# Message layers of a graph network: a step's output product moved one block later, and the queues of ScalarE, GpSimd and VectorE reordered around it

## The chip, the cores and the metric

The kernel runs on the 8 cores of one Trainium2 chip, each core on 16 of the 128 graphs, with no traffic between cores. The metric is the device time of the slowest core, in microseconds, the median over the runs. TensorE is called PE, VectorE DVE, ScalarE ACT, GpSimd POOL and SyncE SP, as in the profile.

## The reference

Four layers follow one another, each `x = layernorm(x + layer(x, adj))`, on `x` of 128 graphs by 64 nodes by 128 features. The layer that the change touches is this one, run twice (l = 0, 1):

```
ai = h @ wi.T ; aj = h @ wj.T
m  = relu(ai[:, :, None, :] + aj[:, None, :, :] + b1)
h  = h + sum_j adj[i, j] * (m @ w2.T + b2)
```

Layer 2 has the same pair sum `relu(hi[i] + hj[j] + b1)`, a product, a layernorm per pair and a sum over j weighted by `adj`; its message part goes through the same functions (the phase `l2b` below). Layer 1 is attention over pairs, layer 3 a normalised adjacency product. The kernel takes the sum over j ahead of the product with `w2`, so that a step needs one small output product.

## The kernel before

A **step** is two graphs (a unit of 128 rows). There are 24 steps: 0 to 7 and 8 to 15 are the two rounds of layer 0, 16 to 23 the message part of layer 2. Layer 1, the first part of layer 2 and its moments stand between steps 15 and 16. A step has 8 tiles (block k = 0 to 3, half b = 0 or 1) of 128 by 1024.

For each tile PE spreads a row of `ai` over PSUM (`near_spread`, L412, two matmuls), and DVE takes the maximum with `-aj` into SBUF (`near_form`, L608). PE then weighs a block's two tiles with the adjacency and adds them up in the bank `near_sums` (`near_weigh`, L459, 16 matmuls of 512 columns a step). Steps 3 to 13 and 19 to 21 rotate three PSUM bank pairs (`near_ring`); steps 6 to 13 and 19 to 21 also leave one tile a step, (3, 1), to ACT and POOL: ACT copies it out of PSUM (L424), POOL adds (L434), ACT rectifies (L444). It is called the side tile below, it is spread second in the step, and DVE has 7 forms in such a step.

The queues are written out by hand; each engine runs its own in order, and semaphores join them:

- **PE**, `near_pe(s, k)`, in the ring: two spreads, then a block of weighing (k = 0, 1: blocks 2, 3 of step s-1; k = 2, 3: blocks 0, 1 of step s), then small products. At k = 1 these are `near_project(s + 2)` (L374, L376) and `near_output(s - 2)` (L482); at k = 3 a transpose (`near_turn`, L360) and `near_gather(s - 1)` (L474, L476). Outside the ring the second spread follows the weighing. Small products all write the one bank `misc`: `near_t` is its first quarter, `near_p` the rest.
- **ACT**, a step: `near_copy_side` (L424), `near_act_sums` (L559: four copies of the step's sums), `near_act_out` (L571: the output of step s-2 out of `near_t`), `near_act_in` (L533, L538, L539: the projections out of `near_p`, then the windows, L551), `near_act_turn` (L444 rectify, L566, L526). In steps 14 and 15 ACT also does the first linear products of layer 1: `stage` (L782) stands behind `near_act_out` of step 14, and the third linear copy (L827, `p`) behind that of step 15.
- **POOL**, `near_pool(s)`: the add of the side tile (L434), the base of step s-2 (L686, L690; three operations in steps 8 to 15, four in layer 2), the selection of step s-1 (L643, L646), the join of step s-2 (L671: base + output into `x`), the split of step s+2 into three bf16 parts (L631 to L637, five operations). SP sends the parts to the rows from which PE spreads (L734).
- **DVE**: a step's forms in order, and after k = 2 the moments of step s-2 (`near_stats`, L616), which wait for the join.

Of the kernel before, what the change touches and what calls it, by code (L numbers as in the profile page):

```python
# [28 lines left out]
NU = GB // 2  # L29
# [7 lines left out]
NEAR_L0 = 2 * NU  # L37
NEAR = 3 * NU
# [144 lines left out]
def program(nc, out, x_nodes, x_feats, adj_cross, adj_diag, adj_nodes_d, adj_rows_d,  # L183
# [12 lines left out]
    with ctx:  # L196
# [147 lines left out]
        def near_weights(s):  # L344
            return ((w[:, W1A, :], w[:, W1B, :], w[:, W2G, :]) if l2b(s) else
                    (w[:, WI0, :], w[:, WJ0, :], w[:, W2T0, :]) if s < NU else
                    (w[:, WI1, :], w[:, WJ1, :], w[:, W2T1, :]))
# [131 lines left out]

        def near_output(pe, s):  # L480
            pe.wait_ge(near["rt_out"], s + 1)
            nc.tensor.matmul(near_t, rt_sb[:, s % 2, :], near_weights(s)[2], start=True, stop=True) \  # L482
                .then_inc(near["o_filled"], 1)

        def near_pe(pe, s, k):
            first, last = (NEAR_L0, NEAR) if l2b(s) else (0, NEAR_L0)
            early = s == NEAR_L0
            one, two = 8 * s + 2 * k, 8 * s + 2 * k + 1
            if early and k == 3:
                near_spread(pe, s + 1, two + 1)  # L490
            elif not early and (s, k) != (NEAR_L0 + 1, 0):
                near_spread(pe, s, one)
            elif early and k == 2:
                near_spread(pe, s, one + 2)
                l2_mean(pe, NG * TILES - 1)
                near_spread(pe, s, two + 2)
            if near_ring(s):
                near_spread(pe, s, two)
            if k >= 2:
                near_weigh(pe, s, k - 2)  # L500
            elif s > first:
                near_weigh(pe, s - 1, k + 2)
            if not early and not near_ring(s):
                near_spread(pe, s, two)
            if k == 1 and s + 2 < last:
                near_project(pe, s + 2)
            if k == 1 and s - 2 >= first:
                near_output(pe, s - 2)
            if k == 3 and s > first:
                if s == 1:  # L510
                    pe.wait_ge(loaded["ident"], 16)
                    pe.wait_ge(loaded["w1"], 16)
                if NU <= s + 3 < NEAR_L0:
                    near_turn(pe, s + 3)
                near_gather(pe, s - 1)
# [58 lines left out]
        def near_act_sums(act, s):  # L574
            if s - 1 >= (NEAR_L0 if l2b(s) else 0):
                near_copy_r(act, s - 1)

        def near_act_out(act, s):
            if s - 2 >= (NEAR_L0 if l2b(s) else 0):
                near_copy_o(act, s - 2)  # L580

        def near_act_in(act, s):
            last = NEAR if l2b(s) else NEAR_L0
            if s + 2 < last:
                near_copy_ac(act, s + 2)
            if s + 3 < last:
                near_window(act, s + 3)
# [51 lines left out]
        def near_select(g_eng, s):  # L639

            g_eng.wait_ge(near["r_out"], s + 1)
            after(g_eng, near["rt_filled"], s - 1)
            nc.gpsimd.tensor_tensor(r_half[:, :, :], r_sb[:, 0:2, :], r_sb[:, 2:4, :], ALU.add) \  # L643
                .then_inc(near["selected"], 1)
            g_eng.wait_ge(near["selected"], 2 * s + 1)
            nc.gpsimd.tensor_tensor(r_own[:, s % 2, :], r_half[:, 0, :], r_half[:, 1, :], ALU.add) \  # L646
                .then_inc(near["selected"], 1)
# [69 lines left out]
        def near_pool(g_eng, s):  # L717
            first, last = (NEAR_L0, NEAR) if l2b(s) else (0, NEAR_L0)
            near_add(g_eng, s)
            if s - 2 >= first:  # L720
                near_base(g_eng, s - 2)
            if s - 1 >= first:
                near_select(g_eng, s - 1)
            if s - 2 >= first:
                near_join(g_eng, nc.gpsimd, s - 2)
            if s + 2 < last:
                near_split(g_eng, s + 2)

        def near_flatten(eng, s, part, signal):

# [592 lines left out]
        def _(v):  # L1323
# [10 lines left out]
            for s in range(NEAR_L0):  # L1334
                for k in range(4):
                    for b in range(2):
                        near_form(s, k, b, v)
                    if k == 2 and s - 2 >= NU:
                        near_stats(v, s - 2)
                    if (s, k) == (1, 1):  # L1340
                        v.wait_ge(loaded["nodes"], 16)
                        nc.vector.tensor_reduce(node[:, :, SUM_ADJ], adj_nodes[:, :, :], AX.X, ALU.add) \
                            .then_inc(sum_adj_ready, 1)
                    if (s, k) == (2, 1):
                        prepare_w2(v)
                    if (s, k) == (3, 1):
                        v.wait_ge(dinv_steps, 2)
                        nc.vector.reciprocal(node[:, :, DINV], degree[:, :]).then_inc(dinv_steps, 1)
                    if (s, k) == (NU + GU + 1, 3):
                        norm_var(v, 0, 0)  # L1350
                    if (s, k) == (NU + GU + 2, 1):
                        norm_rstd(v, 0, 0)
# [41 lines left out]
            for s in range(NEAR_L0, NEAR):  # L1394
                for k in range(4):
                    for b in range(2):
                        near_form(s, k, b, v)
                    if (s, k) == (NEAR_L0, 3):
                        l2_invert(v, 1, 0)
                        l2_invert(v, 1, 1)  # L1400
                    if s == NEAR_L0 + 1 and k < 2:
                        l2_invert(v, 1, 2 + k)
                    if k == 2 and s - 2 >= NEAR_L0:
                        near_stats(v, s - 2)
                    if (s, k) == (NEAR_L0 + GU + 1, 3):
                        norm_var(v, 2, 0)
                    if (s, k) == (NEAR_L0 + GU + 2, 1):
                        norm_rstd(v, 2, 0)
                    if (s, k) == (NEAR - 1, 3):
                        norm_var(v, 2, 1)  # L1410
# [24 lines left out]
        def _(act):  # L1435
# [13 lines left out]
            for s in range(NEAR_L0):  # L1449
                if s == NU + GU + 2:  # L1450
                    norm_std(act, 0, 0)
                near_copy_side(act, s)
                if s == NU + GU + 3:
                    l1_lin_act(act, 0, 2)
                near_act_sums(act, s)
                near_act_out(act, s)
                near_act_in(act, s)
                if s == 2:
                    act.wait_ge(sum_adj_ready, 1)
                    nc.scalar.activation(degree[:, :], node[:, :, SUM_ADJ], ACT.Copy, bias=1.0 + 1e-6) \  # L1460
                        .then_inc(dinv_steps, 1)
                    act.wait_ge(dinv_steps, 1)
                    act.wait_ge(built, 7)
                    nc.scalar.activation(degree[:, :], degree[:, :], ACT.Sqrt).then_inc(dinv_steps, 1)
                    act.wait_ge(b2c_filled, 1)
                    nc.scalar.copy(cols[:, C_B2C:C_B2C + 1], proj[:, 0:1]).then_inc(b2c_out, 1)
                if s == NU + GU + 2:
                    stage(act, 0, 0, xs1, l1["staged"])
                    l1_lin_act(act, 0, 0)
                if s == NU + GU + 3:  # L1470
                    l1_lin_act(act, 0, 3)
                near_act_turn(act, s)
                if s == NU + GU + 2:
                    l1_lin_act(act, 0, 1)
                if s == NU + GU + 3:
                    l1_lin_act(act, 0, 4)
# [75 lines left out]
            for s in range(NEAR_L0, NEAR):  # L1552
                if s == NEAR_L0 + GU + 2:
                    norm_std(act, 2, 0)
                near_copy_side(act, s)
                if s == NEAR - 1:
                    l3_copy(act, 0)
                near_act_sums(act, s)
                near_act_out(act, s)
                if s == NEAR_L0 + 1:  # L1560
                    near_copy_ac(act, s + 2)
                    copy_blocks(act, l2, 1, proj)
                    near_window(act, s + 3)
                else:
                    near_act_in(act, s)
                if s == NEAR_L0 + 2:
                    l2_sum_act(act, 1, proj)
                near_act_turn(act, s)
                if s == NEAR_L0 + GU + 2:
                    l3_stage_act(act, 0)  # L1570
# [186 lines left out]
```

## Time and profile before

| what | value |
|---|---|
| median of 3 runs | 491.17 us (488.83 to 492.24) |
| the profiled execution: its own time | 489.58 us |
| its span (core 2, the slowest) | 487.7 us; the other cores 481.3 to 484.1 us |
| busy: PE, DVE, ACT, POOL | 432.1, 393.3, 250.8, 220.1 us |
| the chain that ended last, by engine | PE 52%, DVE 27%, issue 9%, ACT 5%, POOL 4%, DMA 2% |
| steps 0 to 15; steps 16 to 23 | 13 to 166 us; 394 to 473 us of the span |

Times in the rows are microseconds from the span's start. A timeline row gives start, duration, engine, line, operation, tiles, the count of instructions that the row merges, and in brackets the idle time of the engine before it with what ended it. Rows that are merged overlap a little, since engines pipeline: forms of DVE last 1.22 us but start 1.13 us apart.

### The profile page before, as it was taken

Reading aid. Unit: us, or ns where it says so; the run is one execution under the profiler, and the core shown is the slowest. Engines: PE = TensorE matmul, PEld = TensorE weight load, DVE = VectorE, ACT = ScalarE, POOL = GpSimd, SP = SyncE. Lnnn points to the kernel's source line nnn. Section 1 sums busy time; section 2 is a strip of 40 time slices with the busy share of each in tenths; the row PEclk is TensorE's granted clock in tenths of the full one; section 3 lists DMA queues with packets and bytes.
Section 4 is the critical chain, followed back from the end, with each engine's and each line's share of the span. In section 5 each row is a group of like instructions: output and inputs, shape, how many; then the busy total and the mean of one; then the engine's idle time right before and its main releaser. Section 6 shows DMA issues by size and latency. Waiting matters only on the chain.

```text
span 487.7 us, 7142 instructions; the slowest of 8 cores (481.3 to 487.7 us)
## 1 busy us (share of the span) xinstructions
PE 432.1 (89%) x2578; PEld 158.1 (32%) x2578; DVE 393.3 (81%) x404; ACT 250.8 (51%) x458; POOL 220.1 (45%) x312
## 2 busy tenths in 40 slices
PE   3787999999988799689899989999999998998882
PEld 2223333323322242133233423333343322432342
DVE  5799998998998889769889372778555379999886
ACT  3124335556534357567586577766767542453323
POOL 1343889878772677947002000001004015699451
PEclk9999999999999979879899999999999999999995
DMA  3730000000000000000000000000000000000001
GB/s 99 211 112 9 10 15 12 9 18 9 13 14 1 0 1 2 0 1 1 0 0 1 0 0 2 0 0 2 0 1 8 8 5 10 13 9 15 4 0 44
DMA packets 12490, 8.06 MB, mean 17 GB/s; under 512 B 10272, under 2 KB 11296, under 8 KB 12456
## 3 DMA queue, kind: packets, MB, share of 16 engines
q1 hardware_dynamic: 11672, 6.20, 4.9%
q0 software_dynamic: 352, 1.08, 0.7%
q8 instruction: 21, 0.34, 0.3%
q10 hardware_dynamic: 432, 0.33, 0.3%
q14 instruction: 13, 0.11, 0.1%
HBM read 4.72 MB, written 0.52 MB: 11 GB/s over the span
## 4 chain that ended last, share of the span: by engine, by line
PE 52%; DVE 27%; issue 9%; ACT 5%; POOL 4%; DMA 2%; DVEq 0%; ACTq 0%; POOLq 0%
PE wide L1079 21%; DVE pairs L608 20%; PE sums_b L459 6%; PE wide L412 4%; PE side L1098 3%; PE sums_b L1098 3%; POOL pool_tile L876 3%; PE side L893 2%; PE sums_b L893 2%; PE misc L376 2%; ACT pool_tile L1086 2%; DVE pairs L1044 1%; DMA rows<-in_row_pack 1%; DVE pairs L864 1%; PE misc L374 1%
## 5 line engine op out<-in xcount | busy, mean ns | idle before, releaser
L608 DVE TENSOR_TENSOR pairs<-wide,c_neg 128x1024 f32<-128x1024 f32 x141 | 165.6, 1214 | 13.0 <-PE wide L412 12.0
L1079 PE MATMUL wide<-pairs,w 128*128 128x512 f32 x256 | 122.6, 613 | 2.3 <-ACT pool_tile L1086 2.3
L1044 DVE TENSOR_TENSOR pairs<-p,q 128x2048 f32<-128x2048 f32 (+1 forms) x33 | 76.2, 2324 | 37.4 <-PE wide L1079 26.4
L459 PE MATMUL sums_b<-pairs,windows 128*32 128x512 f32 x768 | 102.3, 606 | 0.9 <-DVE pairs L608 0.7
L1086 ACT ACTIVATE pool_tile<-wide,cols 128x1024 f32<-128x1024 f32 x64 | 70.9, 1114 | 39.4 <-PE wide L1079 38.8
L412 PE MATMUL wide<-spread,sel 64*128 64x512 bf16 x296 | 56.2, 392 | 21.5 <-DVE pairs L608 16.4
L1079 PEld LDWEIGHTS wide<-pairs,w 128*128 128x128 f32 x256 | 45.2, 190 | 71.0 <-issue 65.9
L608 DVE TENSOR_TENSOR pairs<-side,c_neg 128x1024 f32<-128x1024 f32 x40 | 48.7, 1217 | 15.4 <-PE side L412 15.4
L559 ACT ACTIVATE r_sb<-sums_b,block_of 128x128 f32<-128x128 f32 x92 | 26.2, 368 | 54.6 <-PE sums_b L459 54.6
L876 POOL TENSOR_TENSOR pool_tile<-p,q 128x2048 f32<-128x2048 f32 x11 | 39.7, 3623 | 11.7 <-PE sums_b L893 6.6
L864 DVE TENSOR_TENSOR pairs<-p,wide 128x2048 f32<-128x2048 f32 x19 | 42.3, 2278 | 1.0 <-ACT wide L834 1.0
L412 PEld LDWEIGHTS wide<-spread,sel 64*128 64x128 bf16 x296 | 13.7, 93 | 84.4 <-DVE pairs L608 55.5
L1121 POOL TENSOR_TENSOR weights<-inv_rows,adj_rows 128x512 f32<-128x512 f32 x2 | 2.6, 1284 | 84.2 <-DVE inv_rows L1115 84.2
L631 POOL TENSOR_TENSOR a_full<-a_sb,rows 128x128 f32<-128x128 f32 x23 | 14.4, 625 | 55.3 <-ACT a_sb L533 55.2
L566 ACT COPY rt_sb<-misc 128x128 f32<-128x128 f32 x24 | 6.4, 266 | 60.4 <-PE misc L476 60.4
L643 POOL TENSOR_TENSOR r_half<-r_sb 128x256 f32<-128x256 f32 x23 | 16.9, 733 | 41.0 <-issue 28.9
L1062 ACT ACTIVATE pairs<-pairs 128x2048 f32<-128x2048 f32 x16 | 30.4, 1902 | 2.5 <-DVE pairs L1044 2.5
L434 POOL TENSOR_TENSOR pool_tile<-pool_tile,c_pos 128x1024 f32<-128x1024 f32 x11 | 26.0, 2368 | 10.0 <-ACT pool_tile L424 9.9
L459 PEld LDWEIGHTS sums_b<-pairs,windows 128*32 128x32 f32 x768 | 15.3, 108 | 28.9 <-issue 24.9
L881 ACT ACTIVATE pool_tile<-pool_tile 128x2048 f32<-128x2048 f32 x11 | 21.0, 1907 | 3.3 <-POOL pool_tile L876 3.2
L686 POOL TENSOR_SCALAR f_sums<-rows,node 128x128 f32<-128x128 f32 x32 | 19.1, 603 | 0.6
L1098 PE MATMUL side<-pool_tile,window_mean 128*32 128x512 f32 x128 | 17.3, 614 | 2.1 <-ACT pool_tile L1086 2.0
(199 smaller groups left out, 568.2 us busy)
## 6 DMA issues: line engine op xcount, KB each, us to landing
spread<-parts SPq DMA_DIRECT2D x142, 16.0 KB
w<-in_mats SPq DMA_DIRECT2D x1, 768.0 KB, 10.2
rows<-in_row_pack SPq DMA_DIRECT2D x1, 640.0 KB, 8.2
adj_rows<-in_adj_rows_d POOLq DMA_DIRECT2D x1, 512.0 KB, 4.2
adj_loops<-in_adj_diag POOLq DMA_DIRECT2D x1, 512.0 KB, 5.4
x<-in_x_nodes SPq DMA_DIRECT2D x1, 512.0 KB, 9.4
x_t<-in_x_feats SPq DMA_DIRECT2D x1, 384.0 KB, 7.5
adj_blocks<-in_adj_cross SPq DMA_DIRECT2D x1, 320.0 KB, 5.5
```

The lines of the kernel that those rows point to most:

```text
L412: m = nc.tensor.matmul(near_bank(n)[:, h * CH:(h + 1) * CH], sel[of_half, b, :], spread[of_half, s % 2, k * CH:(k + 1) * CH], start=True, ...
L434: nc.gpsimd.tensor_tensor(at, at, c_pos[:, s % 4].unsqueeze(2).to_broadcast([P, 2, 4, D]), ALU.add) \
L459: m = nc.tensor.matmul(near_sums[32 * q:32 * q + 32, :], windows[:, s % 4, q, 32 * k:32 * k + 32], pairs[:, pairs_slot(s, k), at * CH:(at ...
L559: m = nc.scalar.activation(r_sb[:, e, :], near_sums[:, e * D:(e + 1) * D], ACT.Copy, scale=block_of[:, e:e + 1])
L608: nc.vector.tensor_tensor(pairs[:, pairs_slot(s, k), b * 2 * CH:(b + 1) * 2 * CH].rearrange("p (h i d) -> p h i d", h=2, d=D), near_bank(n ...
L864: nc.vector.tensor_tensor(tile_out(forms[:, form_slot("l1", g, n), :]), a, c, ALU.max).then_inc(l1["formed"], 1)
L876: nc.gpsimd.tensor_tensor(tile_out(pool_tile[:, m % 2, :]), a, c, ALU.subtract).then_inc(l1["pooled"], 1)
L1044: nc.vector.tensor_tensor(out_of[:, rows_of], a[:, rows_of], c[:, rows_of], ALU.add) \
L1062: nc.scalar.activation(slot, slot, ACT.Relu).then_inc(l2["relued"], 1)
L1079: m = nc.tensor.matmul(wide[h][:, c * CH:(c + 1) * CH], w[:, W2C, :], forms[:, form_slot("l2", tile), (2 * h + c) * CH:(2 * h + c + 1) * C ...
L1086: nc.scalar.activation(squares[:, tile % 2, h, :], wide[h][:, :], ACT.Square, bias=cols[:, C_B2C:C_B2C + 1]) \
L1098: m = nc.tensor.matmul(scores[g][32 * q:32 * q + 32, :], window_mean[:, 31 - t:63 - t], squares[:, tile % 2, q // 2, (q % 2) * CH:(q % 2 + ...
```

## The change

`near_output(s - 2)` leaves block k = 1 for block k = 2, behind the weighing of that block, and gets one more wait: for ACT's copies of the projection that went before it. ACT takes `near_act_in` ahead of `near_act_out`, in both loops over steps. POOL takes the split of step s+2 ahead of the join of step s-2. DVE takes the moments of step s-2 after k = 3 rather than k = 2.

```diff
@@ near_output
             pe.wait_ge(near["rt_out"], s + 1)
+            pe.wait_ge(near["c_out"], min(s + 5, NEAR if l2b(s) else NEAR_L0))
             nc.tensor.matmul(near_t, rt_sb[:, s % 2, :], near_weights(s)[2], start=True, stop=True) \
@@ near_pe
-            if k == 1 and s - 2 >= first:
+            if k == 2 and s - 2 >= first:
                 near_output(pe, s - 2)
@@ near_pool
+            if s + 2 < last:
+                near_split(g_eng, s + 2)
             if s - 2 >= first:
                 near_join(g_eng, nc.gpsimd, s - 2)
-            if s + 2 < last:
-                near_split(g_eng, s + 2)
@@ vector, both loops (NU, and NEAR_L0)
-                    if k == 2 and s - 2 >= NU:
+                    if k == 3 and s - 2 >= NU:
                         near_stats(v, s - 2)
@@ scalar, steps 0 to 15
                 near_act_sums(act, s)
+                near_act_in(act, s)
                 near_act_out(act, s)
-                near_act_in(act, s)
@@ scalar, steps 16 to 23
                 near_act_sums(act, s)
-                near_act_out(act, s)
                 if s == NEAR_L0 + 1:
                     ...
                 else:
                     near_act_in(act, s)
+                near_act_out(act, s)
```

## Rows read from the trace of the kernel before

**Rows 1.** Waits of DVE, 73 to 143 us: total, times, longest.
```profile
DVE pairs L608 <- PE wide L412: 3.2, 5, 0.6
DVE pairs L608 <- PE side L412: 1.9, 3, 0.6
```
**Rows 2.** Waits of DVE, 417 to 449 us.
```profile
DVE pairs L608 <- PE wide L412: 1.7, 3, 0.6
DVE pairs L608 <- PE side L412: 0.6, 1, 0.6
```
**Rows 3.** Chain that ended last, 104 to 112 us: start, us, what.
```profile
104.83 3.49 DVE pairs L608 x3
...
108.36 0.39 PE wide L412 x2
108.75 1.00 PE sums_b L459 x8
...
110.61 0.22 PE misc L482 x2
110.83 0.34 PE side L412 x2
```
**Rows 4.** Timeline of step 10, output product and the spreads behind it.
```profile
110.45 0.39 PE L482 MATMUL misc<-w,rt_sb 128*128 128x128 f32 x2
...
110.77 0.39 PE L412 MATMUL side<-spread,sel 64*128 64x512 bf16 x2
...
112.30 0.39 PE L412 MATMUL wide<-spread,sel 64*128 64x512 bf16 x2
```
**Rows 5.** Timeline of step 10, ACT's last copy of the projection.
```profile
111.46 0.40 ACT L539 COPY c_pos<-misc 128x256 f32<-128x256 f32 x1
```
**Rows 6.** Timeline of step 10, POOL's queue and the moments on DVE.
```profile
113.01 0.46 POOL L671 TENSOR_TENSOR x<-f_sums,o_sb 128x128 f32<-128x128 f32 x1
...
114.60 0.28 DVE L616 BATCH_NORM_STATS2 halves<-x 128x6 f32<-128x128 f32 x1
...
115.27 0.43 POOL L637 TENSOR_TENSOR parts<-a_rest,parts 128x128 bf16<-128x128 f32 x1
```
**Rows 7.** Timeline of step 14, output product, staging and turn of layer 1.
```profile
145.61 0.49 PE L482 MATMUL misc<-w,rt_sb 128*128 128x128 f32 x2
...
147.63 1.65 ACT L782 ACTIVATE xs<-x,node 128x128 f32<-128x128 f32 x4 [0.91 <-DVE node L769]
...
147.71 0.39 PE L412 MATMUL wide<-spread,sel 64*128 64x512 bf16 x2
...
149.43 0.63 PE L791 MATMUL side<-ident,xs 128*128 128x128 f32 x4 [1.33 <-ACT xs L782]
...
150.42 2.54 DVE L608 TENSOR_TENSOR pairs<-wide,c_neg 128x1024 f32<-128x1024 f32 x2 [0.35 <-PE wide L412]
```
**Rows 8.** Timeline of step 15, ACT's third linear copy and PE's fourth product.
```profile
159.08 0.69 ACT L827 ACTIVATE p<-side,cols 128x512 f32<-128x512 f32 x1 [0.28 <-PE side L796]
...
160.29 0.39 PE L412 MATMUL wide<-spread,sel 64*128 64x512 bf16 x2
...
160.61 1.13 PE L796 MATMUL side<-hn,w 128*128 128x512 f32 x2
```
**Rows 9.** Timeline of step 21, the join and the moments.
```profile
446.08 0.46 POOL L671 TENSOR_TENSOR x<-f_sums,o_sb 128x128 f32<-128x128 f32 x1
...
447.23 0.28 DVE L616 BATCH_NORM_STATS2 halves<-x 128x6 f32<-128x128 f32 x1
```
**Rows 10.** Timeline, DVE's wait for the last step's sums.
```profile
471.48 0.35 DVE L653 TENSOR_SCALAR r_own<-sums_b,block_of 128x128 f32<-128x128 f32 x1 [1.03 <-PE sums_b L459]
```
**Rows 11.** Windows: us, busy of PE, PEld, DVE, ACT, POOL, then PE's granted clock.
```profile
145.00:150.00 5.00, 3.45 (x26) 1.20 (x22) 4.97 (x8) 2.94 (x9) 3.04 (x6) 1.00 0.00 0
165.00:170.00 5.00, 2.66 (x22) 0.61 (x18) 4.36 (x2) 2.00 (x6) 3.60 (x7) 0.97 0.00 0
170.00:176.00 6.00, 5.82 (x24) 2.26 (x24) 4.72 (x4) 2.08 (x2) 6.00 (x2) 0.50 0.00 0
```

## What the change will do, predicted blind

> **What bounds the kernel now.** I read the slices of busy time first, to find the two stretches of message steps in which DVE and PE are both near full; then DVE's waits there; then the chain of waits through one step; then the timeline of single steps. DVE is the pace of these stretches: a form starts 1.13 us after the one before, and only once per step does it stand still. Between 73 and 143 us it waits for PE's spreads eight times, 5.1 us together, 0.6 us at most [rows 1]: once in each of the steps 6 to 13, those with 7 forms. From 417 to 449 us there are four such waits, 2.3 us [rows 2]: steps 18 to 21. In steps 3 to 5, with 8 forms, there is none. The chain shows where a wait comes from: forms, a spread, the weighing of a block, the projections, the output product (0.22 us of the chain), the next spread (0.34), and again forms [rows 3]. So the output product stands on the loop that sets a step, and it need not: its result is used later.
>
> **The output product leaves block 1.** From its start to that of the spread behind it PE needs 110.77 - 110.45 = 0.32 us [rows 4]. I take 0.32 off each of the eleven waits of the steps with a side tile; the chain's 0.22 and the product's whole 0.39 are the bounds. In block 2 it runs behind the weighing; the spread that stands there now starts at 112.30 [rows 4], and comes no later than now, as all before it is 0.32 earlier. DVE, which then is 0.32 earlier too, wants that tile two forms after the first: 111.20 would be the first's start (the spread of 110.77 plus some 0.43), so 111.20 - 0.32 + 2 x 1.13 = 113.14, and the spread ends at 112.69. Cost nothing, with 0.45 to spare. In steps 0 to 5 DVE is not waiting, so nothing is gained there.
>
> **The added wait.** What it waits for, ACT's last copy of the projection, ends at 111.46 + 0.40 = 111.86 [rows 5]; PE is through the weighing by 112.30. Both follow the weighing of block 3. Counted from there, PE comes 0.32 earlier after the change, at 111.98, and the copy some 0.16 earlier, at 111.70, since the output copy no longer stands ahead of it (an estimate: its 0.27 less the overlap of neighbouring copies). That leaves 111.98 - 111.70 = 0.28 us spare: cost nothing, bounds 0 and some 0.3 a step. Queued behind the wait are block 3's spreads; DVE waits for those.
>
> **ACT's order.** In most steps the output copy now comes behind the windows, stands until the product is there, and delays the rectifying by about 1 us, which has a block and a half to spare. Two steps differ. In step 14 the staging of layer 1 is queued behind this copy. Its first copy started at 147.63, as soon as DVE had the normalisation [rows 7]. Now the product comes behind the second spread of block 2, at 147.71 + 0.32 = 148.03, takes 0.49 [rows 7], the copy 0.27: staging at about 148.80, **1.17 us later**. PE already stood 1.33 us for it, with the next spread queued behind its turn, and DVE already stood 0.35 for that spread [rows 7]; nothing covers the delay. In step 15 the copy `p` (159.08) is queued the same way, and PE's fourth linear product waits for it, ahead of the spreads of block 3 [rows 8]. The first product of block 1 now leaves 0.32 earlier, the second spread of block 2 comes at 159.97 instead of 160.29, the output product at 160.29; + 0.49 + 0.27 = 161.05, where `p` starts; + 0.69 = 161.74 for a product that started at 160.61 [rows 8]: **1.13 later**. Sum +2.3; bounds 0.8 each (should DVE's 0.35 be regained) and 1.5 each.
>
> **POOL's order and the moments.** The split takes 115.70 - 113.47 = 2.23 us (from the join's end to that of its last operation) [rows 6]. It comes that much earlier, to no one's gain, as no spread waits for its parts in these steps. The join ends that much later: 113.47 + 2.23 = 115.70 in step 10 [rows 6]. The moments wait for it. One block later, DVE is there a form after the place where they stood: 114.60 + 1.13 = 115.73 [rows 6], less what the step gained. So the cover of a whole block is used up exactly, and what DVE gains in steps 10 to 13 it waits for POOL. POOL's own start hangs on the side tile's spread, which comes behind the moved product and so gains only with the step before. Steps 6 to 8 keep 3 x 0.32 = **-0.96**; of steps 9 to 13, as a step that POOL held is followed by one that it did not, I take one gain, **-0.32** (bounds 0 and five, -1.6). Steps 14 and 15 have no split, and DVE waits for PE there anyway.
>
> In layer 2 the base has one operation more. Step 21: join's end 446.54 + 2.23 = 448.77, DVE there at 447.23 + 1.13 = 448.36 [rows 9]: 0.41 late before anything is gained. Steps 19 and 20 repeat the pattern. So gains of steps 18 to 20 vanish, DVE leaves step 19 some 0.4 late, PE spreads the side tile of step 21 that much later, POOL's add and join follow, and step 21 ends 0.4 + 0.4 = **+0.8** (bounds: POOL in time, four gains, -1.3; twice, +1.6). The last steps have no split. In step 23 the moments go behind the last form, into the 1.03 us in which DVE waits for the sums [rows 10]; PE's last weighing comes **-0.2** earlier. SP's sends only start earlier.
>
> **Sum.** -0.96 - 0.32 + 2.3 + 0.8 - 0.2 = **+1.6 us**. On the profiled execution's own 489.58 that is 491.2. This execution lies 1.6 under the median of the three, so on the median I forecast 491.17 + 1.6 = **492.8 us**.
>
> **The clock.** In 145 to 150 us PE was busy 3.45 of 5 us with the clock granted in full, 2.4 GHz [rows 11]. Ahead of the one drop near by, PE was busy 2.66 of 5 us, and from 170 to 176 us it was granted 0.50, 1.2 GHz, though busy 5.82 of 6 [rows 11]. The wait in step 14 grows from 1.33 to 2.5 us. The Trainium skill (TensorE: Matmul & The Clock Gate, What's actually happening) says that the array's clock follows how busy it has lately been and is halved when it idles. By that rule the longer wait could cost the clock in step 14; by the row of 145 to 150 it holds; I take the row, and the other as a rival.
>
> **Rivals.**
> 1. The clock falls in step 14 (slower). A drop like that of 170 to 176 us [rows 11], 6 us at half level, takes 3 us of PE's work, and PE is what steps 14 and 15 wait for: +1.6 + 3.0 = +4.6, 495.8 on the median; it decides as soon as the clock is under 1 anywhere from 150 to 166 us. Against it: one longer wait, with full work on both sides.
> 2. POOL is in time, since its operations start a little earlier than I count, or DVE's forms come later. Then all eleven waits and step 18's give 0.32: -3.8, with steps 14 and 15 and the end -3.8 + 2.3 - 0.2 = -1.7: 489.5. For it: in step 10 the two meet within 0.03 us; against it: layer 2's 0.41.
> 3. The added wait holds PE, as ACT's copies end later than 0.28 allows. Then the spread of block 3 is late, and the loop keeps its length: the -1.28 of layer 0 is gone, and layer 2 loses some 0.3 a step more: +2.3 + 0.8 + 0.9 - 0.2 = +3.8, 495.0.
> 4. The whole gain without any of the losses, -4.0, 487.2, would need staging not to wait for the copy ahead of it; ACT's order excludes it. No chance of its own.
>
> **How the numbers follow.** Forecast 0.60, clock 0.12, POOL in time 0.18, the added wait 0.10. Bounds of the forecast: low -3.1 (eight times 0.39) + 1.6 - 1.3 - 0.2 = -3.0; high -0.66 (three times 0.22) + 3.0 + 1.6 = +3.9, and to +5 with the rivals. Range 488.3 to 496.3. A change under 1%, 4.9 us, cannot be told from none here. Faster by more needs gains that no term gives: 0.04. Slower by more: half of the clock's case, a third of the added wait's and a tail of the forecast: 0.13. Within: 0.83.
>
> **What would show it.** Right: DVE's waits for PE at 0.3 instead of 0.6 in steps 6 to 8; waits of DVE's moments for POOL's join from step 10 on, about 0.3 in layer 0 and up to 1 in layer 2; PE's turn of layer 1 standing 2.5 instead of 1.33 us; ACT's `p` starting some 2 us later against PE's third product. Wrong: the output product waiting for ACT in block 2; waits of 0.6 that stay; a clock under 1 between 150 and 166 us; moments that never wait; a staging that starts ahead of the output copy.

## The result, and the profile after

The changed kernel takes 492.12 us (median of 22 runs), the kernel before 489.32 us over as many: the ratio is 1.006, 95% interval 1.004 to 1.0081. So it is slower by 2.9 us (2.0 to 4.0). A few runs of both kernels in which the cores of one die ran far slower are left out of the ratio. The profiled execution took 493.56 us; its slowest core, core 0, has a span of 491.4 us.

The table sets the stretches of a run side by side. Each is the time between two instructions of DVE or ACT, so it can be read off any core: step 2's preparation of weights is from the first reduction (L1212) to the reciprocal at L1348; steps 3 to 14 go on to the reciprocal of the normalisation in step 14 (L767); the handover goes on to layer 1's first form (L864); steps 16 to 22 run from ACT's last standard deviations of layer 2 (L1106) to the reciprocal in step 22 (L767); the end runs to DVE's last instruction. Lines are those of before. The values are those of cores on which PE's clock does not fall in the stretch; the last two columns count the cores out of 8 on which it does fall, and are taken up below.

| kernel | step 2 | steps 3 to 14 | handover | steps 16 to 22 | end | falls in step 2 | falls in step 14 |
|---|---|---|---|---|---|---|---|
| before | 11.65 | 97.40 | 18.41 | 55.45 | 31.54 | 1 | 0 |
| after | 11.98 | 96.90 | 20.70 | 56.91 | 31.21 | 4 | 0 |
| after, profiled again (e9) | 11.97 | 96.90 | 20.71 | 56.91 | 31.20 | 5 | 5 |
| e1: POOL's order of before | 11.15 | 95.74 | 20.71 | 54.68 | 31.21 | 2 | 6 |
| e2: product of steps 14, 15 back | 11.98 | 96.92 | 18.41 | 56.92 | 31.21 | 5 | 0 |
| e3: e1 and e2 | 11.15 | 95.74 | 18.41 | 54.68 | 31.22 | 3 | 0 |
| e4: before, with POOL's and DVE's new order | 11.98 | 97.56 | 18.41 | 56.59 | 31.36 | 5 | 0 |
| e5: moments a block later still | 11.98 | 95.16 | 20.57 | 54.51 | 31.47 | 4 | 3 |
| e6: e3, moments after k = 2 | 11.15 | 95.62 | 18.41 | 54.76 | 31.50 | 2 | 0 |
| e7: e3, product issued twice | 11.14 | 96.20 | 18.64 | 54.71 | 31.55 | 0 | 0 |
| e8: POOL's old order in step 2 alone | 11.14 | 96.91 | 20.70 | 56.92 | 31.21 | 1 | 6 |
| e10: product of step 14 alone back | 11.98 | 96.93 | 19.62 | 56.91 | 31.21 | 3 | 0 |

After against before, the stretches give +0.33 - 0.50 + 2.29 + 1.46 - 0.33 = +3.25 us, beside the measured 2.9. Whole runs agree: the shortest span of any core is 480.2 us in 58 runs of before and 483.6 us in 22 of after, 3.4 us apart. The slowest core, which is the time, adds to this what a falling clock costs it.

Layer 1 and the rest of layer 2, between handover and step 16, are not in the table. No edit touches the work there, and a core takes 225.7 to 232.4 us for it, by how far its clock falls. Three cores of one execution of before show it (stretch; us, busy of PE, PEld, DVE, ACT, POOL; PE's granted clock), cores 7, 0 and 2:

```profile
165.82:391.53 225.71, 210.34 (x1066) 75.49 (x1064) 164.44 (x123) 150.14 (x156) 61.91 (x34) 1.00 0.01 2
...
165.17:392.79 227.62, 214.24 (x1066) 76.62 (x1064) 164.58 (x123) 149.95 (x157) 61.91 (x34) 0.98 0.01 2
...
165.64:397.90 232.26, 218.87 (x1066) 77.88 (x1065) 165.15 (x123) 149.93 (x157) 62.92 (x34) 0.96 0.01 2
```

In the first profile of after four cores take 226.2 or 226.3 us there and four 230.6 to 230.8.

What follows reads the stretches one by one in the profile of after. Line numbers from 483 on are one higher than before, as the added wait is a line.

**The product in its own block.** PE's timeline of step 6 (start, duration, engine, line, operation, tiles), with one of ACT's rows:

```profile
77.85 0.61 PE L376 MATMUL misc<-w,xt_near 128*128 128x128 f32 x4
78.39 0.61 PE L412 MATMUL wide<-spread,sel 64*128 64x512 bf16 x4
...
79.10 0.41 ACT L540 COPY c_pos<-misc 128x256 f32<-128x256 f32 x1
...
79.95 0.49 PE L483 MATMUL misc<-w,rt_sb 128*128 128x128 f32 x2
...
80.37 0.39 PE L412 MATMUL side<-spread,sel 64*128 64x512 bf16 x2
```

Before, the product stood between the two; PE's row ahead of those of [rows 4], step 10 of before:

```profile
110.00 0.61 PE L376 MATMUL misc<-w,xt_near 128*128 128x128 f32 x4
```

The projections now go straight into the spreads, 0.54 us from start to start, and the output product starts with the end of the weighing of block 2. The copy it now waits for ended at 79.51, before the product's start at 79.95. But by itself the product holds PE 80.37 - 79.95 = 0.42 us, against 0.32 in block 1 [rows 4]. From these projections to the spread it was 110.77 - 110.00 = 0.77 us, and is 0.54: the way to the spread is 0.23 shorter, not 0.32, as the projections themselves hold the spread off for longer (0.54) than they held off the product (0.45). The period of steps 6 to 9, from projection to projection, went from 8.64 to 8.42 us on every core. So a step gained 0.22 us, not 0.32.

**DVE's waits.** Two tables of after, the first for 73 to 146 us (steps 6 to 13), the second for 417 to 455 us (steps 18 to 21): total, times, longest.

```profile
DVE pairs L609 <- PE wide L412: 2.0, 8, 0.4
DVE halves L617 <- POOL x L672: 1.0, 2, 0.6
DVE pairs L609 <- PE side L412: 0.7, 3, 0.4
```

```profile
DVE halves L617 <- POOL x L672: 2.0, 2, 1.0
DVE pairs L609 <- PE wide L412: 1.0, 3, 0.4
DVE pairs L609 <- PE side L412: 0.4, 1, 0.4
```

Against [rows 1, 2], with stretches 3 and 6 us longer, the waits for PE fall from 5.1 to 2.7 us and from 2.3 to 1.4 us, and a new line stands among them: the moments wait for POOL's join, 1.0 us and 2.0 us.

**POOL on the chain.** The chain that ended last, 105 to 118 us of after (start, us, what):

```profile
105.28 0.42 PE misc L483 x2
...
108.68 1.02 ACT pool_tile L424
...
109.77 2.37 POOL pool_tile L434
...
115.03 0.41 POOL a_full L632
...
117.21 0.47 POOL x L672
...
117.70 0.06 DVE halves L617
```

Before, this stretch of the chain went through DVE's forms and PE [rows 3], and POOL was not in it. Now it leaves PE behind the products of block 3 for ACT's copies, the side tile's the last of them, runs down POOL's whole queue, with the split inside (L632 on), and comes out at the join and the moments. From the add's start to the join's end POOL works without a gap of more than 0.31 us: 117.68 - 109.77 = 7.91 us of a step of 8.6. In layer 2, with one operation more, the same string is 8.6 us.

**Steps 14 and 15.** Timeline of after around the two copies that ACT queues behind the output copy:

```profile
149.97 0.49 PE L483 MATMUL misc<-w,rt_sb 128*128 128x128 f32 x2
150.49 0.27 ACT L572 COPY o_sb<-misc 128x128 f32<-128x128 f32 x1 [1.99 <-PE misc L483]
150.66 1.65 ACT L783 ACTIVATE xs<-x,node 128x128 f32<-128x128 f32 x4
...
152.45 0.63 PE L792 MATMUL side<-ident,xs 128*128 128x128 f32 x4 [1.99 <-ACT xs L783]
...
153.44 2.54 DVE L609 TENSOR_TENSOR pairs<-wide,c_neg 128x1024 f32<-128x1024 f32 x2 [1.63 <-PE wide L412]
...
163.93 0.27 ACT L572 COPY o_sb<-misc 128x128 f32<-128x128 f32 x1 [2.26 <-PE misc L483]
164.09 0.69 ACT L828 ACTIVATE p<-side,cols 128x512 f32<-128x512 f32 x1
164.84 1.12 PE L797 MATMUL side<-hn,w 128*128 128x512 f32 x2 [0.94 <-ACT p L828]
```

The staging starts as the output copy lets it, 150.66, though the normalisation was there more than a microsecond earlier; PE stands 1.99 us for it, DVE 1.63. In step 15 `p` starts behind the copy, and PE's fourth product behind `p`. Compare [rows 7, 8]: 1.33 and 0.35 us in step 14, and a fourth product that waited for nothing.

**Step 2, where nothing was expected.** Timeline of after, DVE's last four instructions of the weight preparation and two rows of POOL's split beside them:

```profile
39.76 0.43 DVE L1218 TENSOR_SCALAR w<-w,w_mean 128x128 f32<-128x128 f32 x1
40.11 0.49 DVE L1219 TENSOR_SCALAR rows<-rows,w_mean 128x128 f32<-128x128 f32 x1
40.63 0.53 DVE L1222 TENSOR_TENSOR w<-w,rows 128x128 f32<-128x128 f32 x1
41.09 0.51 DVE L1223 TENSOR_TENSOR rows<-rows 128x128 f32<-128x128 f32 x1
...
40.06 0.46 POOL L633 TENSOR_TENSOR parts<-a_sb,rows 128x128 bf16<-128x128 f32 x1
...
40.98 0.47 POOL L636 TENSOR_TENSOR parts<-a_full,parts 128x128 bf16<-128x128 f32 x1
```

All four start 0.03 to 0.11 us behind an operation of POOL (those at 39.65 and 40.60 are not shown). Before, POOL's join and split ran beside them too, and the four took 0.43, 0.49, 0.44 and 0.28 us. The last two rows of the meeting, in the kernel before:

```profile
40.21 0.28 DVE L1222 TENSOR_TENSOR rows<-rows 128x128 f32<-128x128 f32 x1
...
40.22 0.56 POOL L634 TENSOR_TENSOR a_rest<-a_full,parts 128x128 f32<-128x128 f32 x1
```

There DVE came 0.01 us ahead of POOL, and it is POOL's operation that is long (0.56; in after the same one takes 0.42). Step 2 grew by 0.33 us.

### The profile page after: what moved, and what is told of

Same layout as the page of the kernel before. It is cut to its first block, busy times and chain, and to the rows that moved or that the text cites. A ratio compares the mean times of both kernels' runs of the same rounds, so it can differ in the third digit from the quotient of the medians.

```text
span 491.4 us, 7166 instructions; the slowest of 8 cores (483.9 to 491.4 us)
## 1 busy us (share of the span) xinstructions
PE 436.3 (89%) x2578; PEld 158.0 (32%) x2578; DVE 394.8 (80%) x404; ACT 252.6 (51%) x458; POOL 220.2 (45%) x312
## 3 DMA queue, kind: packets, MB, share of 16 engines
q0 software_dynamic: 352, 1.08, 0.7%
## 4 chain that ended last, share of the span: by engine, by line
PE 56%; DVE 20%; POOL 10%; ACT 6%; issue 5%; DMA 2%; ACTq 0%; POOLq 0%; DVEq 0%
PE wide L1080 21%; DVE pairs L609 13%; PE sums_b L459 9%; PE wide L412 5%; PE side L1099 3%; PE sums_b L1099 3%; POOL pool_tile L877 3%; DVE pairs L865 2%; PE sums_b L894 2%; ACT pool_tile L1087 2%; DVE pairs L1045 1%; POOL pool_tile L434 1%; DMA rows<-in_row_pack 1%; PE side L412 1%; PE side L797 1%
## 5 line engine op out<-in xcount | busy, mean ns | idle before, releaser
L459 PE MATMUL sums_b<-pairs,windows 128*32 128x512 f32 x768 | 104.6, 619 | 0.6 <-DVE pairs L609 0.5
L412 PE MATMUL wide<-spread,sel 64*128 64x512 bf16 x296 | 57.3, 401 | 19.7 <-DVE pairs L609 15.8
L632 POOL TENSOR_TENSOR a_full<-a_sb,rows 128x128 f32<-128x128 f32 x23 | 14.4, 625 | 55.4 <-ACT a_sb L534 55.3
```

The lines of the kernel that those rows point to most:

```text
L412: m = nc.tensor.matmul(near_bank(n)[:, h * CH:(h + 1) * CH], sel[of_half, b, :], spread[of_half, s % 2, k * CH:(k + 1) * CH], start=True, ...
L459: m = nc.tensor.matmul(near_sums[32 * q:32 * q + 32, :], windows[:, s % 4, q, 32 * k:32 * k + 32], pairs[:, pairs_slot(s, k), at * CH:(at ...
```

## The experiments

e1 to e8 were each timed beside the kernel before and carry their own ratio. e9 and e10 are one profiled execution each, 491.32 and 488.07 us, with one of the kernel before at 488.15.

**e1: POOL's order of before.** The changed kernel with

```diff
@@ near_pool
-            if s + 2 < last:
-                near_split(g_eng, s + 2)
             if s - 2 >= first:
                 near_join(g_eng, nc.gpsimd, s - 2)
+            if s + 2 < last:
+                near_split(g_eng, s + 2)
```

> The changed kernel with POOL's order of before (join, then split); PE, ACT and DVE as changed. Theory of the late join: DVE's moments never wait, so steps 10 to 13 keep their gain (0.6 us) and steps 19 to 21 go from 1.5 us later than before to 0.9 us earlier; POOL's split no longer runs beside DVE's weight preparation in step 2 (0.3 us). Together 3.2 us under the changed kernel, ratio to before 0.997 to 1.002. Rival, the clock: the changed kernel is longer because PE's clock falls more often, POOL's order does not matter; then the ratio stays at 1.004 to 1.008.

Measured: 0.9999 (0.9966 to 1.0032). Steps 3 to 14 come to 95.74 and steps 16 to 22 to 54.68 us, 1.16 and 2.23 us under after. So without POOL's order the change gains 1.66 and 0.77 us against before; POOL's order takes back 1.16 of the first, and of the second three times what there was. Step 2 also fell, by 0.83.

**e2: the output product of steps 14 and 15 back in block 1**, and **e3: e1 and e2 together.**

```diff
@@ near_pe
-            if k == 2 and s - 2 >= first:
+            if k == (1 if s in (NEAR_L0 - 2, NEAR_L0 - 1) else 2) and s - 2 >= first:
```

> The changed kernel, but in steps 14 and 15 the output product stays at block k = 1. Theory of ACT's queue: staging and the third linear copy no longer stand behind a copy that waits for the product, PE's turn of layer 1 waits 1.3 us again and not 2.0, DVE's two waits of 1.6 us there vanish, steps 13 to the first form of layer 1 take 23.2 us as before and not 25.5; ratio to before 0.999 to 1.004, 2.3 us under the changed kernel. Rival, the clock: ratio stays at 1.004 to 1.008.

> Both of the above: what is left is the output product in block k = 2 in all other steps, ACT's order and the later moments. If the two losses are independent and the gain of the moved product is 0.22 us in each of 12 steps: ratio 0.992 to 0.998, below the kernel before. If the moved product gains nothing (rival: PE pays for the third block what it saves): 0.998 to 1.002.

Measured: e2 1.0044 (1.0013 to 1.0075), just above what was expected and by the number alone in the rival's range. But its handover is 18.41 us, exactly that of before, so the theory of ACT's queue holds, and its stretches add up to +1.0 us over before; its shortest span of any core, 481.2 us, is 1.0 above that of before too. What the ratio's 2.1 us has above that goes with the clock: it falls in step 2 on 5 cores, and three take 231 us between handover and step 16. e3 0.9889 (0.9846 to 0.9932), 482.81 us: it beats both kernels, by more than expected. By its stretches e3 gains 0.50 + 1.66 + 0.77 + 0.32 = 3.25 us; the interval is 3.3 to 7.5. Its shortest span of any core, 476.8 us, is 3.4 below that of before, as the stretches say. What is above the sum lies at least in part between handover and step 16, which no edit touches: the middle of e3's eight cores takes 226.1 us there, that of before's 227.6. Whether e3's timing keeps the clock up there, or chance does, is open.

**e4: the kernel before with POOL's and DVE's new order alone.**

```diff
@@ near_pool, vector
+            if s + 2 < last:
+                near_split(g_eng, s + 2)
             if s - 2 >= first:
                 near_join(g_eng, nc.gpsimd, s - 2)
-            if s + 2 < last:
-                near_split(g_eng, s + 2)
...
-                    if k == 2 and s - 2 >= NU:
+                    if k == 3 and s - 2 >= NU:
```

> The kernel before with only POOL's order (split, then join) and DVE's moments after k = 3. Theory of the late join: DVE waits for the join in steps 19 to 21 (0.4 us each and more by step 21), layer 2's message steps 0.8 to 1.5 us longer, steps 10 to 13 unchanged, step 2's weight preparation 0.3 us longer; ratio 1.001 to 1.005. Rival (POOL in time once PE does not gain): 1.000, no waits of the moments.

Measured: 1.0072 (1.0043 to 1.01), more than expected. The late join costs without the moved product too: +0.16 in steps 3 to 14, +1.14 in steps 16 to 22, and step 2's +0.33. These and the end's -0.18 make +1.45, below the interval's 2.1 us. The sum leaves out the clock: 5 of its 8 cores show the fall in step 2 described under e9, and all 8 take 227.7 us or more between handover and step 16, where three of before's take 226.3 or less.

**e5: the moments a block later still**, so that they no longer meet the join.

```diff
@@ vector, both loops
-                    if k == 3 and s - 2 >= NU:
-                        near_stats(v, s - 2)
+                    if k == 0 and s - 3 >= NU:
+                        near_stats(v, s - 3)
...
-                    if (s, k) == (NU + GU + 1, 3):
+                    if (s, k) == (NU + GU + 2, 0):
                         norm_var(v, 0, 0)
```

> After, with DVE's moments of a step moved back by one more block: those of step s-3 follow block 0 of step s (steps 13 and 21 follow the last block of steps 15 and 23). Nothing else differs. Theory of the late join: what POOL's new order costs in steps 9 to 13 and 18 to 21 is only that the moments wait for the join, so with a block's more cover the waits of the moments for POOL (3.0 us in 4 waits over the whole run) go, and the stretch from the start of step 3 to the end of step 14's normalisation goes from 96.90 towards 95.7 us, steps 16 to 22 from 56.91 to 54.7 or 55; step 2 keeps its 11.98 and steps 14 and 15 keep their 25.50. Against before about -3.7 + 0.33 + 2.3 - 0.2 = -1.3 us where no clock falls, ratio 0.995 to 1.003. Rival (POOL's new order costs DVE by running beside its forms, not by the wait): the waits go, the two stretches stay within 0.3 us of 96.90 and 56.91, ratio 1.003 to 1.008.

Measured: 0.998 (0.9949 to 1.001). DVE's waits in e5, for 73 to 146 us and for 405 to 455 us, now hold PE alone:

```profile
DVE pairs L609 <- PE wide L412: 1.5, 8, 0.4
DVE pairs L609 <- PE side L412: 0.5, 3, 0.2
...
DVE pairs L609 <- PE wide L412: 0.5, 2, 0.3
DVE pairs L609 <- PE side L412: 0.3, 1, 0.3
```

The two stretches come to 95.16 and 54.51 us, slightly under e1, with POOL's new order still in place. They are under it because the place after block 0 hides the moments as well: projections follow each other every 8.42 us from step 10 on too, against 8.61 in e1, and three times 0.19 make the 0.58 us between 95.74 and 95.16. So e5 alone could hide a small cost of running beside the forms. Steps 6 to 9, which have no moments, show that there is none: 8.42 us in after and in e1, with and without POOL's new order. Step 2 stays at 11.98. The rival falls: in the message steps the whole cost was the wait.

**e6: e3 with the moments back after k = 2.**

```diff
@@ vector, both loops
-                    if k == 3 and s - 2 >= NU:
+                    if k == 2 and s - 2 >= NU:
```

> The version with POOL's old order and the output product of steps 14 and 15 back in block 1, and with DVE's moments back after block 2: what is left of the change is the output product of the other steps one block later, its wait, and ACT's order. Theory: the moments' place matters only together with the late join, so this equals the version with the moments after block 3 but for the end of the run, +0.2 us: ratio to before 0.988 to 0.994. Rival (the later moments were part of the gain, since with the product moved the join itself comes later): moments wait for POOL's join once a step, by some 0.2 to 0.5 us, and the stretch of steps 3 to 14 is 1 to 3 us above 95.73: ratio 0.994 to 1.0.

Measured: 0.9897 (0.9858 to 0.9936); stretches within 0.12 us of e3's, and the end 0.28 longer. With the join early, DVE's move is worth the end and nothing else.

**e7: e3 with each output product issued twice.**

```diff
@@ near_output
             pe.wait_ge(near["c_out"], min(s + 5, NEAR if l2b(s) else NEAR_L0))
+            nc.tensor.matmul(near_t, rt_sb[:, s % 2, :], near_weights(s)[2], start=True, stop=True)
             nc.tensor.matmul(near_t, rt_sb[:, s % 2, :], near_weights(s)[2], start=True, stop=True) \
```

> The version with POOL's old order and the output product of steps 14 and 15 back in block 1, with each output product issued twice (the second writes the same values). Theory: with the product off block 1, a step waits for PE alone, in two short waits; then 0.2 us more of PE's work lengthens each of the steps 6 to 13 and 18 to 21 by about that: 11 or 12 times 0.2, +2.2 to +2.6 us, plus up to 0.8 in steps 14 to 15; ratio to before 0.993 to 0.999. Rival (DVE's forms bound the step now, PE has room in block 2): nothing is added, ratio 0.986 to 0.992, the stretch of steps 3 to 14 within 0.3 us of 95.73.

Measured: 0.9942 (0.9907 to 0.9976), which agrees with the theory, but the stretches do not: against e3 they are +0.46 in steps 3 to 14, +0.23 in the handover, +0.03 in steps 16 to 22 and +0.33 at the end, 1.05 us where 2.2 to 2.6 was expected. Projections follow each other every 8.53 us in steps 6 to 9, against 8.42, and every 8.61 from step 10 on, as in e3. The chain of e7:

```profile
102.59 0.42 PE misc L483 x2
103.01 0.22 PE misc L484 x2
...
111.13 0.42 PE misc L483 x2
```

From one product to the next, 8.54 us, this chain holds rows of PE alone. So both expectations fell. In steps 6 to 9 PE had room for half of the second product's 0.22 us; from step 10 on, where DVE also takes moments, for all of it.

**e8: the join ahead of the split in step 2 alone.**

```diff
@@ near_pool
+            if s == 2:
+                near_join(g_eng, nc.gpsimd, s - 2)
             if s + 2 < last:
                 near_split(g_eng, s + 2)
-            if s - 2 >= first:
+            if s - 2 >= first and s != 2:
                 near_join(g_eng, nc.gpsimd, s - 2)
```

> After, with POOL's join ahead of the split in step 2 alone, as before; every other step has the new order. Theory (in step 2 the earlier split runs beside DVE's preparation of weights, and that makes DVE's instructions longer): the preparation's stretch goes from 11.98 to 11.15 us, its instructions from 0.43, 0.49, 0.53, 0.51 to about 0.28 each, fewer cores see the clock fall after it, and everything else is as after: -0.8 us against after, -0.8 to -2 on the slowest core, ratio to before 1.000 to 1.004. Rival (the stretch is longer for another reason, the moved product or ACT's order): it stays at 11.98, ratio 1.003 to 1.008.

Timeline of e8, the same four instructions of DVE, and POOL, which now waits for the output copy before its join:

```profile
39.73 0.29 DVE L1220 TENSOR_SCALAR w<-w,w_mean 128x128 f32<-128x128 f32 x1
39.93 0.28 DVE L1221 TENSOR_SCALAR rows<-rows,w_mean 128x128 f32<-128x128 f32 x1
40.24 0.29 DVE L1224 TENSOR_TENSOR w<-w,rows 128x128 f32<-128x128 f32 x1
40.45 0.28 DVE L1225 TENSOR_TENSOR rows<-rows 128x128 f32<-128x128 f32 x1
...
40.74 0.45 POOL L672 TENSOR_TENSOR x<-f_sums,o_sb 128x128 f32<-128x128 f32 x1 [1.08 <-ACT o_sb L572]
```

With POOL idle the four take 0.28 or 0.29 us each, and the stretch 11.14, on every core but one where the clock falls; everything else is as in after. The Trainium skill (SBUF — State Buffer, Who interferes with whom) says that a DVE instruction with two inputs in SBUF contends with a GpSimd instruction that reads it; the 0.53 and 0.51 us of the two TENSOR_TENSOR rows in after against 0.29 and 0.28 agree. It also says that the one that issues first holds the port and the other waits, which the pair of rows from before shows for POOL (0.56 us against 0.42). The whole kernel still came to 1.005 (1.0013 to 1.0087), above what was expected: on 6 of its 8 cores the clock fell in step 14.

**e9: the changed kernel, profiled again.** No edit.

> The changed kernel itself, profiled once more: does the clock fall behind step 14's wait? In its first profile it fell there on none of 8 cores, while it fell on 6, 5 and 3 of 8 in three relatives whose wait has the same 1.99 us. Theory (each core falls or not by where the wait happens to lie against the work before it, and the first profile is one draw): some of the 8 cores show the stretch from step 14's normalisation to layer 1's first form at about 22.2 rather than 20.70 us. Rival (something of the change itself, as the stretch of steps 9 to 13, keeps the clock up there): all 8 cores at 20.70 again.

Measured: on 5 of the 8 cores the handover is 22.2 us instead of 20.70. Windows of e9 (stretch; us, busy of PE, PEld, DVE, ACT, POOL; PE's granted clock), core 7's wait and the time after it, with its turn and weighing; then the same of core 2, which is 4.5 us ahead:

```profile
152.00:156.00 4.00, 2.01 (x11) 0.84 (x14) 1.87 (x3) 2.40 (x6) 1.93 (x4) 0.78 0.00 0
154.50:157.50 3.00, 3.00 (x14) 0.41 (x12) 1.22 (x1) 0.59 (x1) 0.06 (x1) 0.50 0.00 0
...
154.00 0.91 PE L792 MATMUL side<-ident,xs 128*128 128x128 f32 x4 [1.99 <-ACT xs L783]
...
155.37 1.93 PE L459 MATMUL sums_b<-pairs,windows 128*32 128x512 f32 x8
...
147.50:151.50 4.00, 2.01 (x17) 0.77 (x16) 2.36 (x3) 2.39 (x6) 1.93 (x4) 1.00 0.00 0
...
149.51 0.63 PE L792 MATMUL side<-ident,xs 128*128 128x128 f32 x4 [1.99 <-ACT xs L783]
...
150.38 1.07 PE L459 MATMUL sums_b<-pairs,windows 128*32 128x512 f32 x8
```

Core 7 leaves the same wait of 1.99 us at the lower level, 1.2 GHz: eight matmuls of weighing take 1.93 us rather than 1.07. The price is 1.54 us. Over all profiles, the clock fell in step 14 on 20 of the 40 cores of kernels with the late product there (after twice, e1, e5, e8, whose 5 in the expectation should be 6), on none of the 56 of kernels with the early one (before, e2, e3, e4, e6, e7, e10), where the wait is 1.32 or 1.33 us. On 16 of the 20 it cost 1.5 us; on one core of e1 and three of e5 it stayed down for longer and cost 3.1 or 3.2. So the late product, with its longer wait, brings the fall, not on every core, and the first profile of after was one draw. The Trainium skill (TensorE: Matmul & The Clock Gate, What's actually happening) says that the clock follows how busy the array has lately been; the trace agrees as far as that a fall comes behind a wait, but why one core falls and its neighbour does not, with equal waits and equal busy time, is open. The falls in step 2 go the same way: 26 of 48 cores with POOL's new order there, where PE's one long wait is 2.5 to 2.7 us, 9 of 48 with the old one, where it is 1.4 to 2.4.

**e10: the product of step 14 alone back in block 1.**

```diff
-            if k == 2 and s - 2 >= first:
+            if k == (1 if s == NEAR_L0 - 2 else 2) and s - 2 >= first:
```

> After, with the output product of step 14 alone back in block 1; step 15 keeps it in block 2. The forecast's two terms taken apart: step 14's share, 1.17 us, goes, step 15's 1.13 stays, so the stretch from the start of step 14's third block (the normalisation's first operation) to layer 1's first form goes from 25.50 to 24.3 us, PE's wait for the staging returns to 1.33 and DVE's wait in step 15 stays near 1.6 us. Rival (the delays of steps 14 and 15 are one, the second only being what the first pushes on): the stretch goes back to 23.20, or stays at 25.50. Where the clock falls in step 2 or layer 1, the run as a whole moves by more than this.

Measured, in PE's and DVE's rows of e10:

```profile
150.12 0.63 PE L792 MATMUL side<-ident,xs 128*128 128x128 f32 x4 [1.32 <-ACT xs L783]
...
162.51 1.12 PE L797 MATMUL side<-hn,w 128*128 128x512 f32 x2 [0.94 <-ACT p L828]
...
164.00 2.54 DVE L609 TENSOR_TENSOR pairs<-wide,c_neg 128x1024 f32<-128x1024 f32 x2 [1.59 <-PE wide L412]
```

The wait of step 14 is back at 1.32 us, step 15's stay. The handover is 19.62: step 14 cost 1.08 us, step 15 1.21. They are two delays, not one.

## Why the prediction was right or wrong

The time, 492.12, lies in the range and beside the forecast of 492.8. That it comes so near is in part luck: the three runs shown of before lay 1.85 us above the median of the 22, which hides that the change costs more than forecast. The change itself is +2.9 us, not +1.6: still within 1%, but measurably slower. By steps:

- **Which wait ends last.** Right: DVE's once-a-step wait for PE was the loop, and moving the product shortens it, from 0.63 to 0.41 us of waiting in steps 6 to 9. e3 shows the gain alone: steps 3 to 14 and 16 to 22 are 1.66 and 0.77 us shorter.
- **The output product leaves block 1: 0.32 a step.** Wrong in size: 0.22. The term took off the whole time from the product's start to the spread's, but 0.09 us of that stays when the product goes, as the projections then hold the spread off for 0.54 us where they held off the product for 0.45. With the chain's bound, 0.22 [rows 3], the term would have been right. "Cost nothing, with 0.45 to spare" in block 2 held for steps 6 to 9, but not by much: alone behind the weighing the product holds PE 0.42 us, and e7 shows that half of another 0.22 us already lengthens these steps.
- **The added wait.** Right: cost nothing. The copy is done before PE is through with the weighing, and rival 3, that the wait holds PE, falls.
- **ACT's order in steps 14 and 15: +2.3.** Right in both terms: 1.17 and 1.13 forecast, 1.08 and 1.21 measured (e2, e10). Wrong in PE's wait for the staging, which is 1.99, not 2.5: the product now stands between the spread and the turn, so the wait grows only by 1.08 - 0.42 = 0.66 us.
- **POOL's late join.** The mechanism is right, and e5 with steps 6 to 9 shows it to be the wait and nothing else; the pattern of a held step followed by a free one is there (moments at 117.70 and 135.42 wait 0.57 and 0.40 us, those between do not). The size was short. Layer 0: -1.28 forecast, -0.50 measured; of it -0.88 from steps 6 to 9 at 0.22, and +0.38 given back after them. Layer 2: +0.8 forecast, +1.46 measured: the moments wait 1.0 us in step 19 and again in step 21, and what is left of the two waits after the gains is +0.67 and +0.79 (from projection to projection, steps 18 to 20 take 9.59 and 9.73 us against 9.81 and 8.84 before), where 0.4 was counted for each. e4, in which PE gains nothing, gives 0.57 for each, so the join lies further behind than the 0.41 read from step 21; what adds the rest isn't shown. The upper bound, +1.6, holds it.
- **The split comes earlier "to no one's gain" or cost.** Wrong in step 2: +0.33 by its place beside DVE's preparation (e8), a meeting that was not looked for, since the prediction looked at steps 6 on. More cores lose their clock there.
- **The clock in step 14.** The forecast took the row [rows 11] as a sign that the clock holds. It holds in the first profile of after, and not on 5 of 8 cores of the second. Rival 1 was real, in the changed kernel at half its price: 1.54 us, not 3.0 (on four cores of e1 and e5 the full price). Rival 2, POOL in time, fell with the waits of the moments. How much of the median comes from it can't be told from these runs, as only the profiles show where a clock fell.
- **The end: -0.2.** Right in direction, and somewhat more: -0.33 on cores with a steady clock, 0.28 of it by the moments' place (e6).

## What to carry to other kernels

Moving an instruction out of the loop that sets a step pays what the way around it shrinks by, not the instruction's own time: here 0.22 of 0.32 us. Its cost in the new place is another number (0.42 us of PE), and whether the engine has room for it is to be checked there. When two queues are reordered together, follow each consumer to the operation that is now last in its queue, in the special steps (a stage handed over, weights prepared) as well as in the regular ones; here those cost more than the regular steps gained, and undoing POOL's order, and the product's move in two steps, turned 0.6% slower into 1.1% faster, of which the stretches account for 0.7%. e3 with e5's place of the moments was not run.

## What the runs showed of the hardware

- POOL's elementwise operations beside DVE's small ones made DVE's 0.28 us into 0.43 to 0.53 us where POOL's started first (e8 against after); where DVE's started first, POOL's 0.42 became 0.56.
- A wait of 1.99 us of PE was followed by a clock at half level on 20 of 40 cores, and one of 1.33 us on none of 56; a fall cost 1.5 us on 16 of the cores and 3.1 or 3.2 us on four.
- The same work between handover and step 16 took 225.71 us at a granted clock of 1.00, 227.62 at 0.98 and 232.26 at 0.96, on three cores of one execution of before.
- The same two matmuls of the output product hold PE 0.42 us between a weighing and a spread, and 0.32 us between the projections and a spread; without them that way is 0.23 us shorter.
